# A look-up pass on TensorE for one in five source rows, ahead of the pass of the maxima

## The chip, the cores and the metric

The kernel runs on one core of a Trainium2 chip. The metric is the device time of one execution in microseconds (us). Engines are named as the profile names them: PE is TensorE (PEld its weight loads), DVE is VectorE, ACT is ScalarE, POOL is GpSimd, SP the queue that issues most DMAs.

## What is computed

Four graph layers run one after the other over the same graph of 3125 nodes and 103125 edges (sorted by destination), each followed by a residual sum and a layer norm. The change belongs to the last layer, L3, an edge-wise attention:

```
w_m = (efeat @ W_msg + b_msg).reshape(E, 16, 16)
w_a = (efeat @ W_attn + b_attn).reshape(E, 16, 16)
h_src = feat[src][:, :, None]
e1 = w_m * h_src
e2 = w_a * h_src
seg_max = segment_max(e2, dst)
ex = exp(e2 - seg_max[dst])
attn = ex / segment_sum(ex, dst)[dst]
out = segment_sum(e1 * attn, dst).sum(axis=1)
```

`feat` is the node table after three layers, 3125 rows of 16 numbers. `feat[src]`, one row for each edge, is what the change obtains in another way.

## The kernel before

**Layout.** The edges lie as 825 columns of 125. Three columns are a group (`G`), five groups (`PARTS`) are a turn of 15 columns (`SLOTS`), and there are 55 turns (`TURNS`) and 275 groups. Because a group can touch two tiles of nodes, the group-wise passes have 300 steps (`STEPS`).

**The passes, in order.** Two look-up passes serve layer L0 (l0a and l0b), one L1, one L2. In each, PE looks up part of the source rows by products of one-hot columns with the node table split into three bf16 parts (`parts`), DVE picks one of 13 candidates from each product by a multiplication with a mask and a sum, and POOL gathers the other rows by indirect DMA. Layer L3 has no look-up. It has the pass of the maxima (300 steps), which makes `seg_max`, and then the pass of the sums (100 turns of three steps).

**The pass of the maxima.** All source rows are gathered by POOL (`gather`, L603 to L614): for each part of a turn it waits until ACT has written the part's indices into `stage`, and issues three indirect DMAs into `ring`, which holds one turn. ACT (L684 to L689, `empty_part`) waits for a part's three DMAs, copies the rows from `ring` into `rows_of` (the ring copy) and the indices of the same part of the next turn into `stage` (the stage copy). One such part is emptied ahead of each of the first 270 steps (L864 to L869); ACT runs one turn, five steps, ahead of the step that uses the rows. The counter `l3_rows` tells DVE how many groups are there.

A step `s` on the other engines: DVE multiplies edge weights with source rows (`a_product`, for step s + 2), scans two halves for the running maximum (`a_scan`, L1376), keeps the last column (`a_carry`) and adds the result of step s - 2 to `Macc` (`a_add`). PE transposes `e2` (L1686), transposes the running maxima back (`a_back`, L1695), makes the edge weights of step s + 3 (L1678) and selects the last edge of each node by a product with `SE` (`a_sum`, L1703). ACT builds `SE` (L851, L855) and copies the maxima that PE has transposed back out of PSUM (L857, L858). So a late ring copy on ACT holds up the copies behind it, these hold up PE's next `a_back`, and PE's order holds up DVE. Everything runs in the order in which it is written; no scheduler moves anything.

## Time and profile before

| | us |
|---|---|
| median of three runs | 5851.93 (5843.58 to 5854.13) |
| the profiled execution, its own time | 5847.16 |
| its span, first to last instruction | 5845.3 |
| pass of the maxima, from the clearing of `Macc` to the copy of the finished maxima | 3171.6 to 4543.7 |
| gathers of the pass (L611) | 825 |

The profiled execution has 1.9 us outside its span and lies 4.8 us under the median. A row of the timeline shows the start of an instruction or of several like it in a row, their time together, the engine, and in brackets the idle time before with what ended it. A row of a line or a group shows a count, the time of one (ns) and the idle time before all of them. Rows of stretches show busy time of each engine and the granted TensorE clock as a share of 2.4 GHz: 1.00 is 2.4 GHz throughout, 0.50 is 1.2 GHz throughout.

### The profile page before, as it was taken

To read this page: it belongs to the slowest core of one execution; us is meant where nothing else is said; L and a number is where in the kernel's file an instruction comes from. 1 tells how busy PE (TensorE), PEld (TensorE's weight loads), DVE (VectorE), ACT (ScalarE), POOL (GpSimd) and SP (SyncE) were. 2 spreads that over 40 slices of the span, in tenths; PEclk is the share of its full clock that TensorE was granted. 3 is DMA by queue.
4 is the path that set the end of the run, shared out by engine and by line. 5 is a ranking of instruction groups with operands and counts; after the bars stand their busy time and mean duration, and the time that the engine had idled before them with its cause. 6 is when DMAs were issued, how large, how long until landed. Compare 5 with 4: busy or idle time off the path is not lost. (4 is left out here: it accounts for less than half of the span.)

```text
span 5845.3 us, 123510 instructions
## 1 busy us (share of the span) xinstructions
PE 4365.7 (75%) x28821; PEld 3131.2 (54%) x28822; DVE 4299.0 (74%) x7439; ACT 2933.5 (50%) x6167; POOL 3401.5 (58%) x2627
## 2 busy tenths in 40 slices
PE   0248885777658888858884777777777899999994
PEld 0246664656545666636663655655556455555552
DVE  4756653555469999956663777777778899999998
ACT  1436653656423333326661555555556455555552
POOL 2047773666457777727773777777772344444442
PEclk9579986888769898869996999999999899999997
DMA  2423332444423333323332333333333122222221
GB/s 85 172 72 91 91 89 60 121 114 120 108 63 79 77 83 79 77 52 88 91 92 61 64 65 65 64 65 65 64 64 67 57 66 66 65 66 65 66 66 25
DMA packets 384233, 451.95 MB, mean 77 GB/s; under 512 B 154895, under 2 KB 316378, under 8 KB 384065
## 3 DMA queue, kind: packets, MB, share of 16 engines
q1 hardware_dynamic: 308710, 429.80, 26.1%
q0 software_dynamic: 73920, 21.42, 5.5%
q8 instruction: 23, 0.38, 0.0%
q10 hardware_dynamic: 1560, 0.18, 0.0%
q14 instruction: 20, 0.16, 0.0%
HBM read 396.47 MB, written 52.05 MB: 77 GB/s over the span
## 5 line engine op out<-in xcount | busy, mean ns | idle before, releaser
L626 POOL DMA_INDIRECT work<-table,work x990 | 1210.0, 1222 | 833.8 <-issue 516.8
L611 POOL DMA_INDIRECT ring<-table,stage x825 | 997.2, 1209 | 325.0 <-issue 324.1
L1605 PE MATMUL bank<-msplit,work 125*128 125x208 bf16 x8910 | 1050.8, 274 | 94.7 <-DVE wide L994 39.7
L1605 PEld LDWEIGHTS bank<-msplit,work 125*128 125x128 bf16 x8910 | 831.3, 106 | 154.2 <-DVE wide L994 40.7
L648 POOL DMA_INDIRECT wide<-x_table,wide x495 | 610.9, 1234 | 322.3 <-issue 136.3
L1376 DVE TENSOR_TENSOR_SCAN work<-work,carry,bank 128x375 f32<-128x375 f32 x600 | 563.5, 981 | 249.8 <-issue 240.0
L672 ACT ACTIVATE wide<-wide 125x240 f32 (+2 forms) x715 | 313.3, 447 | 826.6 <-DVE wide L1017 381.9
L668 POOL TENSOR_TENSOR work<-work 125x768 f32<-125x768 f32 x200 | 364.5, 1823 | 576.7 <-ACT work L880 576.7
L1615 PE MATMUL bank<-wide 125*128 x2700 | 399.7, 200 | 343.4 <-issue 259.7
L994 DVE TENSOR_TENSOR wide<-bank,work 125x416 f32<-125x416 f32 (+1 forms) x825 | 444.8, 544 | 286.5 <-PE bank L1605 279.9
L1615 PEld LDWEIGHTS bank<-wide 125*128 125x128 bf16 x2700 | 261.2, 100 | 571.6 <-issue 507.1
L1754 PE MATMUL bank<-work 125*125 125x512 f32 x1200 | 548.1, 593 | 0.0
L1695 PE MATMUL bank<-ident,work 128*125 128x128 f32 x1800 | 274.0, 289 | 343.2 <-ACT work L672 343.0
L703 ACT ACTIVATE work<-work,lows 125x1125 bf16<-125x1125 bf16 x330 | 388.2, 1224 | 129.7 <-DMA work<-key_dram 121.9
L1703 PE MATMUL bank<-work 125*125 125x256 f32 x1800 | 444.7, 382 | 0.0
L1695 PEld LDWEIGHTS bank<-ident,work 128*125 128x125 f32 x1800 | 220.5, 188 | 404.6 <-ACT work L672 403.9
L999 DVE TENSOR_REDUCE work<-wide 125x32 f32<-125x416 f32 (+1 forms) x825 | 425.4, 532 | 0.0
L1547 PE MATMUL bank<-work,wide 90*128 90x256 bf16 x2475 | 381.0, 300 | 34.4 <-DVE wide L1101 32.8
L707 ACT ACTIVATE work<-work,one_col 125x1125 bf16<-125x1125 bf16 x330 | 388.7, 1226 | 5.4
L1434 DVE TENSOR_TENSOR work<-bank,wide 125x1536 f32<-125x1536 f32 x200 | 350.6, 1753 | 54.8 <-issue 51.6
L880 ACT ACTIVATE work<-work 125x768 f32<-125x768 f32 x200 | 168.6, 843 | 361.3 <-DVE work L1441 361.3
L1703 PEld LDWEIGHTS bank<-work 125*125 125x125 f32 x1800 | 316.7, 189 | 37.5
(251 smaller groups left out, 8208.7 us busy)
## 6 DMA issues: line engine op xcount, KB each, us to landing
wide<-S_dram SPq DMA_DIRECT2D x240, 480.0 KB, 3.4
work<-pen_dram SPq DMA_DIRECT2D x300, 187.5 KB, 3.3
work<-key_dram SPq DMA_DIRECT2D x165, 281.2 KB, 3.9
work<-in_dst_flat SPq DMA_DIRECT2D x200, 183.1 KB
work<-ef_parts SPq DMA_DIRECT2D x500, 72.5 KB
S_dram<-work SPq DMA_DIRECT2D x60, 480.0 KB, 2.5
wide<-rel_dram SPq DMA_DIRECT2D x55, 468.8 KB, 4.7
ef_parts<-wide SPq DMA_DIRECT2D x330, 58.6 KB
```

The source lines that it names most:

```text
L611: pool.indirect_dma_start(out=ring[:, k, 0:width], out_offset=None, in_=source, in_offset=bass.IndirectOffsetOnAxis(ap=stage[:, k:k + 1].b ...
L626: pool.indirect_dma_start(out=tring[par][:, NT + k, :], out_offset=None, in_=source, in_offset=bass.IndirectOffsetOnAxis(ap=tstage[par][:, ...
L648: pool.indirect_dma_start(out=tring1[par][:, NT1 + k, :], out_offset=None, in_=x_table, in_offset=bass.IndirectOffsetOnAxis(ap=tstage1[par ...
L707: ins = nc.scalar.activation(oh[par][:, m, 0:NT * P], oh[par][:, m, 0:NT * P], ACT.Relu, scale=-1.0, bias=one_col[:])
L994: v.tensor_tensor(picked[j][:, 0:n_of], source, mask[par][:, 2 * j:2 * j + n_of, :].unsqueeze(2).to_broadcast([P, n_of, F, TH]), ALU.mult) ...
L999: ins = v.tensor_reduce(tring[par][:, 2 * j:2 * j + n_of, :], picked[j][:, 0:n_of], X, ALU.add)
L1376: ins = v.tensor_tensor_scan(run_max[sl][:, half, :], rows[sl], bank[:, 2 + half, 0:GE], carry[:, half, ds(g, 1)], ALU.add, ALU.max)
L1605: ins = mm(bank[:, j % 4, c * 256:c * 256 + UW], oh[par][:, m, (2 * j + c) * P:(2 * j + c) * P + 128], parts[:, q, m, :, :].rearrange("p f ...
L1615: ins = mm(acc[:, ds(tile * AW, 3 * F)], Sb[slot][0:P, j * G + k, :], V[:, ds(group * G + k, 1), :, :].rearrange("p c q f -> p (c q f)"), ...
L1695: ins = nc.tensor.transpose(bank[0:P, 4 + k // 2, c0:c0 + 128], run_max[sl][:, half, k * P:(k + 1) * P], ident[:])
L1703: ins = mm(bank[0:P, 6 + sl, 0:FF], SE[sl][:, k, :], run_maxT[sl][:, k, :], start=(k == 0), stop=(k == G - 1))
L1754: ins = mm(bank[0:P, 5 + sl, :], SB[sl][:, k, :], EP[sl][:, k, :, :].rearrange("p i w -> p (i w)"), start=(k == 0), stop=(k == G - 1))
```

## The change

After the third layer norm and before the clearing of `Macc` a new pass stands, of 11 rounds. A round looks up the last part (three columns) of each of five turns in a row, 15 columns, so that the 11 rounds make 165 of the 825 columns. The pass uses the form of the other look-ups: DVE splits the node table (`split`), clears two buffers of one-hots, and in each round SP loads the key rows (468.8 KB, one buffer), DVE makes mask and one-hots (`m_find`), PE makes 18 products of 208 columns for each of the five parts (`m_look_up`, four pairs of PSUM banks used in turn), and DVE multiplies (`m_mult`) and sums (`m_reduce`) each part straight into `rows_of`. PE and DVE, and SP too, go on to the pass of the maxima when `md` says that all 55 parts are there.

In the pass of the maxima POOL gathers and ACT empties four parts of each turn in place of five; the fourth counts twice in `l3_rows`. The lists of what the other engines do in a step are as they were. The gather waits for nothing but the table in DRAM and ACT's `stage`; ACT's list is the same, parts of turn 0, one part of turn 1, then step 0, which waits for PE.

```diff
+            sp.wait_ge(ev("parts_ready"), 5)
+            with sp.Fori(0, TURNS // PARTS) as it:
+                sp.wait_ge(mo, it + 1)
+                settle(sp)
+                rows_at = ...
+                sp.dma_start(m_row, rows_at.to_broadcast([128, PARTS, GE])).then_inc(mr, 16)
+            sp.wait_ge(md, TURNS + 2 * PARTS)
...
-                    for part in range(PARTS):
+                    for part in range(PARTS - 1):
                         pool.wait_ge(s_part[part], it + 1)
...
-                copy(rows_of[:, ds(col, G), :], ring[:, c:c + G, 0:F]).then_inc(l3_rows, 1)
+                copy(rows_of[:, ds(col, G), :], ring[:, c:c + G, 0:F]).then_inc(l3_rows, 1 + (part == PARTS - 2))
...
-                        empty_part(it * 2 + (half + 1), part, src_i)
+                        if part < PARTS - 1:
+                            empty_part(it * 2 + (half + 1), part, src_i)
                         maxima(it * (2 * PARTS) + step, step % 2)
...
+            split(xn[:])
+            for t in m_ohs:
+                do(v.memset(t.rearrange("p m w -> p (m w)"), 0.0))
...
+            v.memset(nt[2][:], 0.0).then_inc(ev("parts_ready"), 1)
+            def m_find(it, par):
+                v.tensor_tensor(m_masks[par]..., ALU.is_equal).then_inc(mk, 1)
+                dve.wait_ge(mr, it * 16 + 16)
+                for m in range(HALVES):
+                    ins = v.tensor_scalar(m_ohs[par][:, m, 0:MI * P], m_row[0:P]..., lows[:, m:m + 1], None, ALU.is_equal)
+                ins.then_inc(mo, 1)
+            def m_mult(it, par, j):
+                dve.wait_ge(mt, it * PARTS + (j + 1))
...
+                v.tensor_tensor(m_picked[j], source, m_masks[par]..., ALU.mult).then_inc(mp, 1)
+            def m_reduce(it, j):
+                v.tensor_reduce(rows_of[...], m_picked[j], X, ALU.add).then_inc(md, 1)
+            def m_turn(it, par, ahead=True):
+                m_mult(it, par, 0)
+                m_mult(it, par, 1)
+                m_reduce(it, 0)
+                m_mult(it, par, 2)
+                m_reduce(it, 1)
+                if ahead:
+                    m_find(it + 1, 1 - par)
+                m_mult(it, par, 3)
+                m_reduce(it, 2)
+                m_mult(it, par, 4)
+                m_reduce(it, 3)
+                m_reduce(it, 4)
...
+            dve.wait_ge(md, TURNS + 2 * PARTS)
             do(v.memset(Macc, 0.0))
...
+            def m_look_up(it, par, j):
+                if j == 0:
+                    pe.wait_ge(mo, it + 2)
+                freed = {0: 0, 4: 1}.get(j, j + 1 - PARTS)
+                pe.wait_ge(mp, it * PARTS + (freed + PARTS))
+                for c in range(G):
+                    for m in range(HALVES):
+                        for q in range(3):
+                            ins = mm(bank[:, 2 * (j % 4) + c // 2, ...], m_ohs[par]..., parts[:, q, m, :, :]..., ...)
+                ins.then_inc(mt, 1)
...
+            pe.wait_ge(md, TURNS + 2 * PARTS)
```

DVE, between the third layer norm and the pass of the maxima. Before, the clearing of `Macc` (125x6656) follows the layer norm's last product at once:

```order
L1185 TENSOR_TENSOR xn<-xn,nt 125x400
L1356 MEMSET wide 125x6656
L377 TENSOR_LOAD sched
L1367 ISA
L1367 TENSOR_TENSOR work<-bank,wide 125x512
```

Now, at the new pass's start (behind the split), its first instructions, and at its end:

```order
L1373 MEMSET wide 125x1880 x2
L1377 MEMSET nt 125x25
L1380 TENSOR_TENSOR wide<-iota,per_edge 125x195
L1384 TENSOR_SCALAR wide<-wide,lows 125x1875 x2
L1394 TENSOR_TENSOR wide<-bank,wide 125x624 x2
L1398 TENSOR_REDUCE wide<-wide 125x48
```

```order
L1394 TENSOR_TENSOR wide<-bank,wide 125x624
L1398 TENSOR_REDUCE wide<-wide 125x48 x2
L1423 MEMSET wide 125x6656
L383 TENSOR_LOAD sched
L1434 ISA
```

The clearing and the first products of the pass of the maxima now stand behind all 11 rounds.

ACT, in the loop of the pass of the maxima, from one step's `SE` to the next step's first distance. Before, with ring copy and stage copy between the steps, as everywhere:

```order
L855 ACTIVATE work<-work,one_col 125x375
L672 ACTIVATE work<-bank 125x512
L672 ACTIVATE work<-bank 125x256
L672 ISA
L672 ACTIVATE wide<-ring 125x48
L672 ISA
L672 ACTIVATE stage<-src_i 125x3
L102 REGISTER_ALU
L851 ISA
L851 ACTIVATE work<-iota,step_dst 125x125
```

Now, ahead of each fifth step:

```order
L868 ACTIVATE work<-work,one_col 125x375
L685 ACTIVATE work<-bank 125x512
L685 ACTIVATE work<-bank 125x256
L102 REGISTER_ALU
L864 ISA
L864 ACTIVATE work<-iota,step_dst 125x125
```

The two copies are gone there, and stand as before ahead of the other four.

POOL, the loop of the gather, one turn; before:

```order
L606 UNCONDITIONAL_BRANCH
L606 ISA
L611 DMA ring<-table,stage 125x16 x15
L606 REGISTER_ALU
L606 COMPARE_AND_BRANCH
```

and now:

```order
L619 UNCONDITIONAL_BRANCH
L619 ISA
L624 DMA ring<-table,stage 125x16 x12
L619 REGISTER_ALU
L619 COMPARE_AND_BRANCH
```

Three of fifteen gathers are out of each turn.

## Rows read from the trace of the kernel before

**Rows 1.** The page: POOL's busy tenths in 40 equal slices of the span.

```profile
POOL 2047773666457777727773777777772344444442
```

**Rows 2.** Lines L611 and L1376: counts, durations (ns), first and last start.

```profile
L611 POOL DMA_INDIRECT ring<-table,stage x825: 1205/1209/1221, 3179.9 to 4427.2; - x165
...
L1376 DVE TENSOR_TENSOR_SCAN work<-work,carry,bank x600: 962/976/998, 3191.6 to 4538.4; 128x375 f32<-128x375 f32 x150
```

**Rows 3.** Busy time by stretch: l0b, L2's look-up, maxima with and without gathers.

```profile
core 0: us, PE busy (x) PEld busy (x) DVE busy (x) ACT busy (x) POOL busy (x), PEclk, DMA share, GB/s
1000.00:1500.00 500.00, 378.88 (x3072) 304.30 (x3073) 274.55 (x666) 307.45 (x494) 333.60 (x269) 0.82 0.47 117
2640.00:3100.00 460.00, 391.49 (x3484) 308.90 (x3483) 306.05 (x711) 295.90 (x402) 367.60 (x304) 0.96 0.39 92
...
3400.00:3900.00 500.00, 357.92 (x2316) 299.92 (x2314) 367.08 (x661) 296.01 (x884) 399.36 (x331) 1.00 0.35 65
4435.00:4530.00 95.00, 78.47 (x530) 65.88 (x529) 80.37 (x153) 59.98 (x155) 0.00 (x0) 1.00 0.32 70
```

**Rows 4.** Waits from 3400 to 3900: us in total, times, longest.

```profile
ACT wide L672 <- DMA ring<-table,stage: 200.3, 110, 2.3
...
POOL ring L611 <- ACT stage L672: 0.3, 1, 0.3
```

**Rows 5.** Timeline, DVE behind the last gather: scans, two to a step.

```profile
4446.06 1.88 DVE L1376 TENSOR_TENSOR_SCAN work<-work,carry,bank 128x375 f32<-128x375 f32 x2 [1.46 <-issue]
...
4460.95 1.88 DVE L1376 TENSOR_TENSOR_SCAN work<-work,carry,bank 128x375 f32<-128x375 f32 x2 [1.46 <-issue]
```

**Rows 6.** Timeline, ACT there: copies of the maxima with the shorter wait.

```profile
4452.71 0.87 ACT L672 ACTIVATE work<-bank 125x512 f32<-125x512 f32 x2 [0.73 <-PE bank L1695]
```

**Rows 7.** Groups by shape, 3400 to 3900: ring copy and stage copy.

```profile
L672 ACT ACTIVATE wide<-ring 125x48 f32 x110 | 26.7, 243 | 200.3 <-DMA ring<-table,stage 200.3
L672 ACT ACTIVATE stage<-src_i 125x3 int32 x110 | 21.0, 190 | 0.0
```

**Rows 8.** Groups by shape, L2's look-up: DVE's multiplications and sums.

```profile
L994 DVE TENSOR_TENSOR wide<-bank,work 125x416 f32<-125x416 f32 x220 | 129.5, 589 | 74.4 <-PE bank L1605 72.6
L999 DVE TENSOR_REDUCE work<-wide 125x32 f32<-125x416 f32 x220 | 126.6, 575 | 0.0
...
L994 DVE TENSOR_TENSOR wide<-bank,work 125x208 f32<-125x208 f32 x55 | 20.2, 367 | 0.0
L999 DVE TENSOR_REDUCE work<-wide 125x16 f32<-125x208 f32 x55 | 19.7, 358 | 0.0
```

**Rows 9.** Lines L1078 (one-hots of relations) and L1269 (clearing one-hots).

```profile
L1078 DVE TENSOR_SCALAR wide<-wide,pcol x55: 698/709/1122, 1674.1 to 2510.8; 90x1875 bf16<-90x1875 bf16 x55
...
L1269 DVE MEMSET work<- x2: 999/999/999, 324.2 to 325.5; 125x1129 uint32 x2
```

**Rows 10.** Timeline, PE in L2's look-up, at both clock levels.

```profile
2896.90 0.71 PE L1605 MATMUL bank<-msplit,work 125*128 125x208 bf16 x6
...
2898.62 1.24 PE L1605 MATMUL bank<-msplit,work 125*128 125x208 bf16 x12
...
2901.09 2.26 PE L1605 MATMUL bank<-msplit,work 125*128 125x208 bf16 x12
```

**Rows 11.** Timeline, start of L2's look-up: split, first and last; PE's loop entered.

```profile
2588.09 0.58 DVE L1189 MEMSET msplit<- 125x624 uint32 x1 [0.20 <-DVE xn L1185]
...
2593.71 1.48 DVE L1197 CAST msplit<-yn 125x208 bf16<-125x208 f32 x2
...
2625.63 1.72 PE L1605 MATMUL bank<-msplit,work 125*128 125x208 bf16 x9 [5.32 <-DVE wide L994]
```

**Rows 12.** DMA issues from 1660 to 2560: count, KB each, us to landing.

```profile
wide<-rel_dram SPq DMA_DIRECT2D x54, 468.8 KB, 4.7
```

**Rows 13.** Timeline, start of the pass of the maxima: DVE's clearing, PE's first products.

```profile
3171.55 5.61 DVE L1356 MEMSET wide<- 125x6656 f32 x1 [1.34 <-issue]
...
3179.09 0.90 PE L1678 MATMUL bank<-W,work 99*125 99x256 bf16 x3 [17.70 <-DMA work<-ef_parts]
```

More of the change, by code:

```diff
@@ L258, in build @@
         rel_oh = [cut(R, SLOTS * P + 5, dt=BF16) for _ in range(2)]
+        MI = PARTS * G
+        m_x = Carve(big)
+        m_row = m_x(128, PARTS, GE, dt=BF16)
+        m_ohs = [m_x(P, HALVES, MI * P + 5, dt=BF16) for _ in range(2)]
+        m_picked = [m_x(P, G, F, TH) for _ in range(PARTS)]
+        m_masks = [m_x(P, MI, TH) for _ in range(2)]
         cut = Carve(big)
-        cut.at = 0
         xT = cut(F, N)
@@ L351, in build @@
         u_x, u_s, u_val, u_stage, u_sum, u_acc = (sem(f"u_{x}") for x in ("x", "s", "val", "stage", "sum", "acc"))
+        mr, mo, mk, mt, mp, md = (sem(f"m_{x}") for x in ("row", "oh", "mask", "te", "pick", "red"))
         u_hi, u_r1, u_mid, u_r2, u_lo = (sem(f"u_{x}") for x in ("hi", "r1", "mid", "r2", "lo"))
@@ L678, in stage_first @@
             def stage_first(idx):
-                for part in range(PARTS):
+                for part in range(PARTS - 1):
                     c = part * G
@@ L861, in _ @@
             stage_first(src_i)
-            for part in range(PARTS):
+            for part in range(PARTS - 1):
                 empty_part(0, part, src_i)
@@ new lines, in m_mult @@
+            def m_mult(it, par, j):
+                dve.wait_ge(mt, it * PARTS + (j + 1))
+                dve.wait_ge(md, it * PARTS + (j + 1) + PARTS)
+                if j == 0:
+                    dve.wait_ge(mk, it + 1)
+                b = 2 * (j % 4)
+                source = bank[0:P, b:b + 2, :].rearrange("p b w -> p (b w)")[:, 0:G * 256].rearrange("p (g w) -> p g w", g=G)[:, :, 0:UW].rearrange("p g (f t) -> p g f t", f=F)
+                v.tensor_tensor(m_picked[j], source, m_masks[par][:, G * j:G * j + G, :].unsqueeze(2).to_broadcast([P, G, F, TH]), ALU.mult).then_inc(mp, 1)
@@ new lines, in m_reduce @@
+            def m_reduce(it, j):
+                dve.wait_ge(mp, it * PARTS + (j + 1 + PARTS))
+                v.tensor_reduce(rows_of[:, ds(it * (PARTS * SLOTS) + (j * SLOTS + SLOTS - G), G), :], m_picked[j], X, ALU.add).then_inc(md, 1)
+            def m_turn(it, par, ahead=True):
[11 more added lines that the diff above has]
+                m_reduce(it, 4)
@@ L1356, in _ @@
+            n_m = TURNS // PARTS
+            m_find(0, 0)
+            m_turn(0, 0)
+            with dve.Fori(0, (n_m - 3) // 2) as it:
+                for j in range(2):
+                    m_turn(it * 2 + (j + 1), 1 - j)
+            m_turn(n_m - 2, 1)
+            m_turn(n_m - 1, 0, ahead=False)
+            dve.wait_ge(md, TURNS + 2 * PARTS)
             do(v.memset(Macc, 0.0))
@@ L1667, in _ @@
             te_pass("l2")
+            def m_look_up(it, par, j):
+                if j == 0:
+                    pe.wait_ge(mo, it + 2)
[4 more added lines that the diff above has]
+                        for q in range(3):
+                            ins = mm(bank[:, 2 * (j % 4) + c // 2, (c % 2) * 256:(c % 2) * 256 + UW], m_ohs[par][:, m, (G * j + c) * P:(G * j + c) * P + 128],
+                                     parts[:, q, m, :, :].rearrange("p f t -> p (f t)"), start=(m == 0 and q == 0), stop=(m == HALVES - 1 and q == 2))
+                ins.then_inc(mt, 1)
+            pe.wait_ge(ev("parts_ready"), 5)
+            for j in range(PARTS):
+                m_look_up(0, 0, j)
+            with pe.Fori(0, (TURNS // PARTS - 1) // 2) as it:
+                for i in range(2):
+                    for j in range(PARTS):
+                        m_look_up(it * 2 + (i + 1), 1 - i, j)
+            pe.wait_ge(md, TURNS + 2 * PARTS)
             A_w.give(pe)
```

8 lines of the change are left out of this document (added).

## The prediction

> **What bounds the kernel now.** The page's busy slices come first. POOL is at 7 tenths from the 22nd slice to the 30th and falls to 2 in the 31st [rows 1]; the rows of the gather's line put the 825 gathers into that stretch, 3179.9 to 4427.2 [rows 2]. This is nearly all of the pass of the maxima, whose scans run from 3191.6 to 4538.4 [rows 2]. The change touches nothing behind the pass, so only its length and what is put ahead of it count.
>
> The stretches then show who is full. From 3400 to 3900 DVE is busy 367 us of 500, PE 358, ACT 296, POOL 399 [rows 3]; nobody is full, but POOL's gathers follow each other without a pause for work: 824 intervals in 1247.3 us are 1.514 us each, of which 1.21 are busy [rows 2], and in 500 us POOL waited once for indices, 0.3 us [rows 4]. ACT on its side waited 110 times for gathered rows, 200 us in all [rows 4]. A step needs three gathers, 3 x 1.514 = 4.54 us, and 110 steps in 500 us are 4.55. So the gather sets the pace, and ACT hands it on.
>
> What is next is seen behind the last gather. There POOL is idle and DVE is at 80.4 of 95 us [rows 3]. Two scans of DVE four steps apart start at 4446.06 and 4460.95 [rows 5]: 14.89 / 4 = 3.72 us a step. The waits inside that DVE has left there are of the kind "issue" (1.46 us once in a loop turn of two steps [rows 5]), the engine's own loop; ACT and PE wait for DVE's scan. So DVE's own list is the bound under the gather, 0.82 us a step lower.
>
> **The change, part by part.**
>
> *Fewer gathers.* Twelve instead of fifteen per five steps: 12 x 1.514 = 18.17 us, 3.63 us a step. That is below 3.72, by 2%: the gather just leaves the path and DVE takes over. ACT must keep its ring copies, though, in four of five steps, 243 + 190 ns each time [rows 7], and the stretch of rows 5 has none of them. Lower bound of a step: 3.72. Upper bound: the copies lie on the path whole, 3.72 + 0.8 x 0.43 = 4.07. The shorter of the waits that ACT has there before its copies of the maxima is 0.73 us [rows 6], more than 0.43, so they fit into it. I take 3.74 for the 270 steps with gathers, near the lower end, since POOL at 98% will now and then be late. First scan to last, 299 intervals: 270 x 3.74 + 29 x 3.72 = 1118, and some 5 us for a start with PE at the lower clock, 1123. Before: 3191.6 to 4537.5 (the last scan pair starts 0.9 before 4538.4), 1346. **Gain 223.**
>
> *The start of the pass.* Before, the first scan came 20.0 us after the clearing of Macc began (3171.55 [rows 13], 3191.6 [rows 2]), because the second product waited for the ring. Now the rows of turn 0 lie there. What remains is the load of the edge features, which SP issues only after the new pass, just as DVE begins to clear: PE's first products came 7.5 us after the clearing's start (3179.09 [rows 13]); products, transposes and second product add some 6. First scan 13.5 after: **gain 6.5.** That load costs nothing more because the clearing (5.61) covers most of it as before.
>
> *The new pass.* It is serial: PE and DVE do nothing else, and the pass of the maxima waits for its end. Beside it only POOL works, and not for long. ACT empties turn 0, one part of turn 1, and then stands at step 0, which waits for PE. So POOL gathers 12 + 12 + 3 = 27 of its 660, 41 us, and stops. Terms:
> - split: 2588.09 - 0.2 to 2593.71 + 1.48 [rows 11], 7.3;
> - two clearings of 1880 words, from 999 ns for 1129 [rows 9], up to 1.66 each, 3.6 with gaps;
> - key rows, 468.8 KB: a load of that size landed in 4.7 [rows 12], 5.0 with its issue;
> - two comparisons of 1875 at 0.709 [rows 9], 1.4.
>
> Then the rounds. PE: six products take 0.71 and twelve 1.24 [rows 10], so six more cost 0.53, and 90 take 7.9. DVE: from 208 to 416 elements a multiplication grows from 367 to 589 ns and a sum from 358 to 575 [rows 8]; at 624 that gives 0.81 and 0.79, less the overlap of 0.08 with the next instruction 1.45 for a part, 7.25 for five. With mask and comparisons (1.55) DVE has 8.8 us of work a round. They overlap, but not at the seam: the first part of a round goes into the banks that the fifth part of the round before still holds, so PE starts when DVE has multiplied that one. DVE then has two sums left (1.45) against PE's 18 products and their way (1.8), waits some 0.5, and 0.8 more for the second part; from the third on it lags behind PE. Sum 10.3 us, with PE idle for about 2.5 of it. The key rows of the next round were asked for a round earlier and are hidden (4.7 against 10.3).
>
> Whether PE keeps its clock is open. The granted clock was 0.96 in L2's look-up, 0.82 in l0b, which is the same look-up with more waits in it, and 1.00 in the pass of the maxima [rows 3]. At the lower level, 1.2 GHz, twelve products take 2.26 in place of 1.24 [rows 10], 18 some 1.5 more. If the first two parts of every round, which stand behind PE's idle time and which DVE waits for, ran so, a round would be 10.3 + 3.0 = 13.3; I take 11.0, a fourth of the way, since L2's look-up is the nearest row. In the Trainium skill, the page "TensorE: Matmul & The Clock Gate", section "A second HAM failure mode: psum-queue depth-cycling", says that PE which cycles through banks and idles a little between groups of products swings between the two levels all the time; l0b's 0.82 agrees, and L2's 0.96 hardly does. By that rule a round would be 13.3 or more.
>
> First round at the lower clock: 14.3. A standstill as PE met when it first entered the loop of L2's look-up, 5.32 [rows 11]: 5.3 (nothing, if the code is there in time). Nine rounds at 11.0: 99.0. The last has no comparisons for a next: 9.4, and its two sums 1.5. All: 7.3 + 3.6 + 5.0 + 1.4 + 14.3 + 5.3 + 99.0 + 9.4 + 1.5 = **147 lost.** With rounds of 10.3 it is 140, with 13.3 it is 170.
>
> *At no cost.* 110 copies fewer on ACT; they lay beside other waits. SP's wait for the end of the new pass has only the first feature loads behind it, and those are not needed earlier.
>
> Sum against the profiled execution: 5847.2 + 147 - 6.5 - 223 = 5764.7, so **5765 us**. That execution lies 4.8 under the median of its runs, which I leave in the range.
>
> **The rivals.**
> 1. *The new pass at 1.2 GHz throughout.* A round is 15.6 + 1.9 at the seam = 17.5, ten of them 65 us more: 5830. For it: 0.82 in l0b, and 2.5 us of PE idle in every round. Against: even there most of the time was granted at the upper level. 7%. The page named above is the rule behind this rival.
> 2. *ACT's copies lie on the path after all.* Steps of 4.07, 270 x 0.33 = 89 more: 5854, no change. For it: the waits of ACT in rows 6 are small and every late copy delays PE's next transposes. Against: 0.73 is above 0.43. 5%.
> 3. *Slower: the gather still sets the pace.* If the four parts of a turn come in steps of 4.54 each and POOL can't use the fifth step to get ahead (because nothing is staged for it then), five steps take 4 x 4.54 + 3.72 = 21.9, 4.38 a step, 270 x 0.64 = 173 more: 5938. The gain pays for the new pass only while a step is under 3.74 + 82.5 / 270 = 4.05; from there the change is a loss. Against: four parts lie staged ahead, and in rows 4 POOL practically never lacked indices. 5%.
> 4. *The change does nothing for the steps and only adds its pass* is the far end of 3 (steps of 4.54, 6000 us), under 1%.
>
> **How the numbers follow.** My own case has 83%, by its bounds 5736 (round 10.3, steps 3.66 through quicker loop turns) to 5810 (round 13.3, steps 3.82). To reach eight in ten with the rivals' share the range is 5728 to 5825. About 0.2% (12 us) is what a measurement of this kernel tells from no change. Faster by more: my case and most of rival 1, 0.89; the same: rival 2, 0.05; slower: rivals 3 and 4 and the worse half of 2, 0.06.
>
> **What would show it.** In the profile after: scans of the pass of the maxima 1123 us from first to last, 3.7 a step, while POOL stays over 75% busy and ACT's wait for ring DMAs is small (right), or still tens of us per 500 (rival 3). The same step time with and without gathers would show that DVE is the bound; longer steps with gathers, ACT waiting for nothing, rival 2. The clearing of Macc should begin some 147 us later than before, at about 3319, with products of 208 columns in 55 sets of 18 ahead of it; the granted clock of that stretch tells the round's length, 0.9 or so for 11 us, 0.5 for 17.5. POOL should stand still for most of that stretch after 27 gathers. If it did not, or the pass of the sums behind changed by more than a few us, I have missed a link.

## The result and the profile after

The changed kernel takes **5756.4 us** (median, 5751.1 to 5763.2) against 5853.0 for the kernel before beside it (5843.6 to 5858.5): ratio 0.984, 95% interval 0.983 to 0.985, so 97 us faster. The profiled execution is one of 5763.2 us with a span of 5761.4; the span before was 5845.3, 83.9 longer.

In the page's 40 slices POOL [rows 1] now has two holes: the 23rd slice, in which the look-up pass runs, and an earlier end, in the 31st. TensorE's clock stands under POOL's row, in tenths of full speed.

```profile
POOL 2047872666637777726774267777770344444442
...
PEclk9999996888859888878998899999999999999997
```

The gather's line and the scans' line (L624 and L1443 now; they answer to [rows 2]): count, durations in ns, first and last start.

```profile
L624 POOL DMA_INDIRECT ring<-table,stage x660: 1205/1209/1498, 3187.6 to 4321.2; - x165
```

```profile
L1443 DVE TENSOR_TENSOR_SCAN work<-work,carry,bank x600: 961/974/998, 3327.1 to 4453.5; 128x375 f32<-128x375 f32 x150
```

The scans begin 135.5 us later and end 84.9 us earlier. From first to last they take 1126 us in place of 1347. Twenty-seven of the 660 gathers start before the first scan; then POOL stands until 3333.88.

Four stretches, as in [rows 3]: the look-up pass in its first 50 us and after that, the pass of the maxima with gathers and without.

```profile
core 0: us, PE busy (x) PEld busy (x) DVE busy (x) ACT busy (x) POOL busy (x), PEclk, DMA share, GB/s
3190.00:3240.00 50.00, 36.15 (x360) 34.40 (x360) 34.90 (x51) 2.67 (x13) 31.19 (x26) 0.87 0.27 54
3240.00:3312.00 72.00, 57.51 (x630) 55.87 (x630) 61.97 (x90) 0.00 (x0) 0.00 (x0) 1.00 0.16 40
3400.00:3900.00 500.00, 414.44 (x2797) 349.28 (x2797) 420.14 (x799) 335.82 (x1014) 386.76 (x321) 1.00 0.39 77
4340.00:4440.00 100.00, 83.26 (x565) 70.54 (x566) 84.64 (x163) 62.04 (x160) 0.00 (x0) 1.00 0.32 71
```

With gathers DVE is busy 84.0% of the time, without them 84.6%: the two stretches no longer differ. Before they did, 73.4% against 84.6% [rows 3]. The waits from 3400 to 3900 (total, times, longest) say the same. ACT's wait for gathered rows, 200.3 us in [rows 4], is gone from the list, and POOL now waits for ACT.

```profile
ACT work L685 <- PE bank L1783: 159.4, 133, 2.5
...
DVE work L1443 <- issue: 78.3, 66, 1.7
POOL ring L624 <- ACT stage L685: 16.4, 16, 1.9
```

The new pass in the timeline, rows of DVE and PE: its split begins, the key rows have landed and the first comparison starts, the first products (the row ends with the stretch asked for), the last round with the two waits of DVE at its seam (the place where one round follows the other), and then the clearing and the first scan.

```profile
3178.22 0.58 DVE L1203 MEMSET msplit<- 125x624 uint32 x1 [0.20 <-DVE xn L1199]
...
3194.92 1.33 DVE L1384 TENSOR_SCALAR wide<-wide,lows 125x1875 bf16<-125x1875 bf16 x2 [4.69 <-DMA wide<-key_dram]
...
3196.35 3.85 PE L1745 MATMUL bank<-msplit,wide 125*128 125x208 bf16 x23 [27.15 <-DVE wide L1384]
...
3303.81 8.22 PE L1745 MATMUL bank<-msplit,wide 125*128 125x208 bf16 x90 [2.04 <-DVE wide L1394]
...
3305.63 0.81 DVE L1394 TENSOR_TENSOR wide<-bank,wide 125x624 f32<-125x624 f32 x1 [0.46 <-PE bank L1745]
3307.24 0.81 DVE L1394 TENSOR_TENSOR wide<-bank,wide 125x624 f32<-125x624 f32 x1 [0.80 <-PE bank L1745]
...
3315.75 5.61 DVE L1423 MEMSET wide<- 125x6656 f32 x1 [1.45 <-issue]
...
3327.06 1.87 DVE L1443 TENSOR_TENSOR_SCAN work<-work,carry,bank 128x375 f32<-128x375 f32 x2
```

The ledger of the two profiled executions: the layer norm ahead of the pass ended at 3178.02 (3178.22 less the idle 0.20), against 3170.21 before (3171.55 less 1.34 [rows 13]), +7.8, in which the change has no part: in the traces of the experiments below, with the same program ahead of it, it ends anywhere from 3165.9 to 3178.7. From there to the clearing 137.73 us against 1.34, +136.4. From the clearing to the first scan 11.3 against 20.0, -8.7. First to last scan 1126.4 against 1346.8, -220.4. Behind it +1.0. Sum: 7.8 + 136.4 - 8.7 - 220.4 + 1.0 = -83.9, the difference of the spans.

### The profile page after: what moved, and what is told of

It reads as the page before. It is cut to its first block and busy times, and to the rows that moved or that the text cites. A ratio compares the mean times of both kernels' runs of the same rounds, so it can differ in the third digit from the quotient of the medians.

```text
span 5761.4 us, 125531 instructions
## 1 busy us (share of the span) xinstructions
PE 4426.6 (77%) x29811; PEld 3184.7 (55%) x29812; DVE 4362.6 (76%) x7596; ACT 2889.1 (50%) x6056; POOL 3203.4 (56%) x2462
## 5 line engine op out<-in xcount | busy, mean ns | idle before, releaser
L1672 PE MATMUL bank<-msplit,work 125*128 125x208 bf16 x8910 | 1035.8, 271 | 94.0 <-DVE wide L1008 41.0
L624 POOL DMA_INDIRECT ring<-table,stage x660 | 798.4, 1210 | 410.0 <-issue 272.0
L1672 PEld LDWEIGHTS bank<-msplit,work 125*128 125x128 bf16 x8910 | 819.2, 104 | 150.0 <-DVE wide L1008 38.2
L1443 DVE TENSOR_TENSOR_SCAN work<-work,carry,bank 128x375 f32<-128x375 f32 x600 | 562.7, 979 | 177.5 <-issue 173.5
L685 ACT ACTIVATE work<-bank 125x512 f32<-125x512 f32 x600 | 262.0, 489 | 380.9 <-PE bank L1783 380.8
L1774 PE MATMUL bank<-ident,work 125*128 125x125 f32 x1800 | 251.7, 276 | 194.3 <-DVE work L1443 192.5
L1774 PEld LDWEIGHTS bank<-ident,work 125*128 125x128 f32 x1800 | 190.6, 143 | 304.7 <-issue 302.9
## 6 DMA issues: line engine op xcount, KB each, us to landing
wide<-rel_dram SPq DMA_DIRECT2D x55, 468.8 KB, 4.6
```

What stands on the lines that cost most here:

```text
L624: pool.indirect_dma_start(out=ring[:, k, 0:width], out_offset=None, in_=source, in_offset=bass.IndirectOffsetOnAxis(ap=stage[:, k:k + 1].b ...
L685: copy = lambda o, i: nc.scalar.activation(o, i, ACT.Copy)
L1443: ins = v.tensor_tensor_scan(run_max[sl][:, half, :], rows[sl], bank[:, 2 + half, 0:GE], carry[:, half, ds(g, 1)], ALU.add, ALU.max)
L1672: ins = mm(bank[:, j % 4, c * 256:c * 256 + UW], oh[par][:, m, (2 * j + c) * P:(2 * j + c) * P + 128], parts[:, q, m, :, :].rearrange("p f ...
L1774: ins = nc.tensor.transpose(bank[:, 2 + half, k * P:(k + 1) * P], e2[sl][:, k, half * 128:(half + 1) * 128], idn)
```

## The experiments

**The two halves apart.** The four kernels of this part and the next ran once each, and executions of one kernel above differ by up to 15 us, so small differences are read from the traces. First the 12 gathers without the look-up pass, so that a fifth of the source rows is left stale:

```
-            dve.wait_ge(ev("tab"), 4)
-            split(xn[:])
...
-            m_turn(n_m - 1, 0, ahead=False)
```

> The look-up pass is left out and POOL still gathers only four of five parts, so 165 source rows are not right. Theory (the gather set the pace at 4.54 us a step, with twelve gathers a turn DVE's own list sets it at 3.72 to 3.75, and the look-up pass is a plain addition of some 136 us): steps as in the changed kernel, 3.75; the time 136 lower, but the ring must fill again ahead of the first step, 9 us until the first scan and some 13 in the first steps: 5756 - 136 + 22 = 5642. Rival (the steps got shorter because the pass gives POOL a start, not because of fewer gathers): steps drift back towards 4.5, 5800 or more.

Measured: 5641.7 us, 204 under the kernel before beside it (5846.0). Then the pass alone, into a spare buffer, with all 15 gathers kept:

```
-                v.tensor_reduce(rows_of[:, ds(it * (PARTS * SLOTS) + ...
+                v.tensor_reduce(m_spare[:, ds(it * (PARTS * G) + j * G, G), :], m_picked[j], ...
...
-                    for part in range(PARTS - 1):
+                    for part in range(PARTS):
```

> The look-up pass runs and writes into a spare buffer, and POOL gathers and ACT empties all five parts as before the change. Theory: steps of 4.54 as before, the pass adds its 136 us, of which 25 come back because the ring is full when the first step begins: 5853 + 136 - 25 = 5964. Rival (the pass is partly hidden beside the gathers): 5853 + 136 less 50 or more, 5930 or less, with POOL busy all through the pass.

Measured: 5943.4 us, 97 above. That is 20 under the first theory. The rows of DVE at the start of the pass of the maxima, first with the pass alone, then with the gathers alone, show where a part of them went.

```profile
3304.15 5.61 DVE L1423 MEMSET wide<- 125x6656 f32 x1 [1.45 <-issue]
...
3315.48 1.87 DVE L1443 TENSOR_TENSOR_SCAN work<-work,carry,bank 128x375 f32<-128x375 f32 x2
```

```profile
3170.79 5.61 DVE L1363 MEMSET wide<- 125x6656 f32 x1 [1.34 <-issue]
3185.28 0.69 DVE L1374 TENSOR_TENSOR work<-bank,wide 125x512 f32<-125x512 f32 x1 [8.89 <-ACT wide L678]
...
3190.61 1.87 DVE L1383 TENSOR_TENSOR_SCAN work<-work,carry,bank 128x375 f32<-128x375 f32 x2
```

Without the pass DVE waits 8.89 us for ring copies after the clearing, with 12 gathers as with 15, and the first scan comes 19.8 us behind the clearing's start. With the pass it comes 11.3 behind, with 15 gathers as with 12. So the quick start belongs to the pass and not to the fewer gathers. The rest is the lead. The rows of the gather's line up to the first scan count 33 gathers with the pass alone, against 8 in the kernel before:

```profile
L625 POOL DMA_INDIRECT ring<-table,stage x33: 1208/1212/1222, 3175.5 to 3224.1; - x33
```

25 more gathers at 1.514 are 37.9 us. The start took 8.7 us less and the scans 28.9 (1317.9 against 1346.8), 37.6 in all; the 136.4 us of the pass less these are 99, and 97 were measured. Where the gather is the bound, each gather done beside the pass comes off the time.

**Is 12 the right number?** Nine gathers (the rows of one more part left stale), and thirteen (one row fetched twice):

```
-                    for part in range(PARTS - 1):
+                    for part in range(PARTS - 2):
```

> As the changed kernel, but a second part of every turn is neither gathered nor looked up, so those rows are not right: nine gathers a turn, 2.72 us of POOL a step. Theory (DVE is the bound): steps of 3.72, 7 us in all, 5749. Rival 'the gather still sets the pace': steps under 3.4, 5660 or less. Rival 'ACT's copies lie on the path': a fifth of 0.43 us less a step, 23 us, 5733.

```
-                        for k in range(part * G, (part + 1) * G):
+                        for k in range(part * G, (part + 1) * G + (part == PARTS - 2)):
```

> As the changed kernel, with one gather more a turn, into a column of the ring that nobody reads: thirteen gathers, 13 x 1.514 / 5 = 3.94 us a step. Theory (at twelve POOL is just under DVE's 3.72, so that one more makes it the pace again): steps of 3.94, 270 x 0.19 = 51 us more, 5807, and ACT waits for ring DMAs again. Rival 'DVE bounds with room to spare': steps stay at 3.75, 5757.

Measured: 5744.6 and 5794.0 us. Between the 21st scan pair and the 266th a step takes 3.741 us with nine, 3.751 with twelve, 3.900 with thirteen. With nine POOL is busy for only 58% of the stretch, and DVE for 84.5%, hardly more than the 84.0% with twelve:

```profile
3400.00:3900.00 500.00, 417.14 (x2816) 351.71 (x2817) 422.32 (x805) 331.55 (x964) 290.82 (x241) 1.00 0.37 76
```

So at twelve the gather is off the path and DVE is the bound; at thirteen the gather is back (13 x 1.514 / 5 = 3.94). The 3.900 is lower only because POOL starts with a lead: from the 106th pair to the 266th, when the lead is used up, a step takes 3.942. A fifth part fewer was as much as was needed, with 2% to spare.

**The seam of two rounds.** DVE's comparisons go to the end of a round, for the round after next:

```
+                if ahead:
+                    m_find(it + 2, par)
```

> One edit in the look-up pass: DVE makes the comparisons of the round after next at the end of a round, behind its last two reductions, and no longer in the middle of the next round's work. Nothing else is changed. My reading of the trace of the changed kernel: at the seam of two rounds DVE stands 0.46 and 0.80 us for TensorE's banks and TensorE 2.04 us for DVE, because DVE's own list of a round is full and its comparisons stand where the banks are ready. Theory 1 (the seam is DVE's): with the comparisons under the two waits a round falls from 10.35 to about 9.1 us (10.35 less 0.46 and 0.80), TensorE's rest falls to about 0.8 us, and ten rounds give back 11 to 13 us: about 5744. Rival A (DVE's list bounds the round whatever its order): 10.35 as before, 5756. Rival B (the granted clock falls because of the other order): rounds of 12 or more, 5775. Rival C (a round is TensorE's 8.2 us and what its first products wait for): the same gain as theory 1, but with DVE waiting elsewhere.

Measured: 5750.3 us, ratio 0.982 (0.981 to 0.984), an interval that overlaps with that of the changed kernel. The trace is sharper. PE's rounds, three starts in a row (the last row is the last round's first products):

```profile
3267.87 8.22 PE L1747 MATMUL bank<-msplit,wide 125*128 125x208 bf16 x90 [0.99 <-DVE wide L1394]
3277.09 8.22 PE L1747 MATMUL bank<-msplit,wide 125*128 125x208 bf16 x90 [0.99 <-DVE wide L1394]
3286.21 1.96 PE L1747 MATMUL bank<-msplit,wide 125*128 125x208 bf16 x20 [0.90 <-DVE wide L1394]
```

A round is 9.21 us instead of 10.35, and PE's idle time 0.99 instead of 2.13. The 1.14 us are the two waits of DVE at the seam, less two tenths: in the changed kernel's rounds of 10.35 they are 0.64 and 0.71 (at the last seam, shown above, 0.46 and 0.80). From the layer norm's end to the clearing the pass takes 126.4 us instead of 137.7. So a round was bound neither by PE's products nor by the sum of DVE's work, but by the order of DVE's list at the seam. With the new order DVE does not stand between two rounds from the fourth to the last but one, and its own list, 9.2 us, is the bound.

**What DVE's bound is made of.** DVE's loop of the pass of the maxima does four steps in a turn:

```
-            with dve.Fori(0, STEPS // 2 - 2) as it:
-                groups, tiles = groups_of(DVE, it * 2 + 2, 4), tiles_of(DVE, it * 2, 2)
+            with dve.Fori(0, STEPS // 4 - 1) as it:
+                groups, tiles = groups_of(DVE, it * 4 + 2, 6), tiles_of(DVE, it * 4, 4)
```

> One edit: DVE's loop of the pass of the maxima does four steps in a turn instead of two, so that it loads its registers from the schedule twice in four steps instead of four times. No other engine's loop is changed. In the trace of the changed kernel two steps hold 6.22 us of work and then 0.90 or 1.49 us in which DVE is idle by 'issue' while two register loads run (0.42 or 1.00 and 0.53 us); with 9 gathers instead of 12 a step still took 3.741 us, so the gather isn't what sets 3.75. Theory 1 (the loads are part of DVE's bound): DVE alone would need about (2 x 6.22 + 1.2 to 1.5) / 4 = 3.4 to 3.5 us a step; the steps behind the last gather come to that, 3.73 before; and the gather becomes the bound of the others, 12 x 1.514 / 5 = 3.63. Scans 1125 to about 1090 us, 5720. Rival A (the loads hide another limit, a round trip between the engines): 3.73 to 3.75 as before, 5756. Rival B (a load takes longer for more registers, six instead of four): 3.65, half of the gain, 5740.

Measured: **5707.5 us**, ratio 0.975 (0.973 to 0.977), 49 under the changed kernel. The scans take 1078 us, 47 less. The rows to compare are those behind the last gather. First the changed kernel: DVE's scan pairs in two turns of two steps, and DVE's register loads in each (durations in ns, shortest/middle/longest).

```profile
4398.03 1.88 DVE L1443 TENSOR_TENSOR_SCAN work<-work,carry,bank 128x375 f32<-128x375 f32 x2 [0.84 <-issue]
...
4405.79 1.88 DVE L1443 TENSOR_TENSOR_SCAN work<-work,carry,bank 128x375 f32<-128x375 f32 x2 [1.47 <-issue]
...
4412.93 1.88 DVE L1443 TENSOR_TENSOR_SCAN work<-work,carry,bank 128x375 f32<-128x375 f32 x2 [0.85 <-issue]
```

```profile
L383 DVEq TENSOR_LOAD <-sched x2: 359/442/526, 4396.7 to 4397.2; - x2
...
L383 DVEq TENSOR_LOAD <-sched x2: 540/754/968, 4403.8 to 4404.9; - x2
```

Four steps, 4398.03 to 4412.93, are 14.90 us. What the profile calls "issue" ahead of a turn is two register loads from the schedule, 0.36 + 0.53 us or 0.97 + 0.54, and between and behind them some 0.45 us of register and semaphore instructions; the first half us of it all is still covered by the arithmetic. Now the kernel with four steps in a turn:

```profile
4331.38 1.88 DVE L1443 TENSOR_TENSOR_SCAN work<-work,carry,bank 128x375 f32<-128x375 f32 x2 [1.71 <-issue]
...
4345.65 1.88 DVE L1443 TENSOR_TENSOR_SCAN work<-work,carry,bank 128x375 f32<-128x375 f32 x2 [1.71 <-issue]
```

```profile
L383 DVEq TENSOR_LOAD <-sched x6: 343/876/1414, 4329.2 to 4359.2; - x6
```

One idle stretch in four steps instead of two, 14.27 us. That is 3.57 a step and not the 3.4 to 3.5 expected, since the load of six words takes 1.41.

The profiled execution gains 10 us more behind the scans, in the pass of the sums, which the edit does not touch. Waits of DVE at the same line there (total, times, longest), first of the changed kernel, then of this one:

```profile
DVE work L1501 <- issue: 51.8, 97, 0.7
```

```profile
DVE work L1501 <- issue: 41.7, 97, 0.7
```

It is 0.1 us a turn, and it is there in every kernel below that has the unrolled loop. What the edit changes for the loop of that pass is only where it lies in DVE's program; more on this under the lead for the gather.

**Where a load begins.** The next kernel has the four steps, the seam's order too, and lets the load begin at a multiple of four words:

```
-                groups, tiles = groups_of(DVE, it * 4 + 2, 6), tiles_of(DVE, it * 4, 4)
+                groups, tiles = groups_of(DVE, it * 4, 8)[2:], tiles_of(DVE, it * 4, 4)
```

> The changed kernel with DVE's four steps in a turn (5707.5 in its run) and with the comparisons at the end of a round (11.4 us less look-up pass in its run), and one new edit: the register load of the groups reads eight words from a multiple of four instead of six words from two words further. In the trace of the changed kernel the load of four words takes 0.36 us in every other turn, where it begins at a multiple of four words, and 0.97 or more where it begins two words further; in the run with four steps in a turn the six words from two words further take 1.42 us and four words from a multiple of four 0.34. Theory 1 (where a load begins sets its time): the eight words take 0.35 to 0.7 us; DVE's own step falls from 3.57 to about 3.3; the gather holds the steps up to the last gather, those behind it fall to 3.3: 5707.5 - 11 - 9 to 14 = 5682 to 5687. Rival A (a load takes longer for more words, wherever it begins): 1.4 us or more, steps behind the last gather 3.57, 5696.

Measured: 5682.2 us, ratio 0.971 (0.969 to 0.972), as expected in sum, but not in its parts: of the 23.5 us between the two profiled executions the seam is worth 11.4 and the scans 4.7 (9 to 14 were expected), and 7.9 are the earlier end of the layer norm, which no edit touches. The same rows as above:

```profile
4337.37 1.88 DVE L1445 TENSOR_TENSOR_SCAN work<-work,carry,bank 128x375 f32<-128x375 f32 x2 [0.95 <-issue]
...
4350.89 1.88 DVE L1445 TENSOR_TENSOR_SCAN work<-work,carry,bank 128x375 f32<-128x375 f32 x2 [0.96 <-issue]
```

```profile
L383 DVEq TENSOR_LOAD <-sched x4: 342/471/600, 4335.9 to 4350.1; - x4
```

Eight words from a multiple of four take 0.60 us, six words from two words further 1.41. Four steps take 13.52, 3.38 a step. Up to the last gather, though, a step takes 3.596, as with the slower load (3.593), and the wait that the change had removed is back, now as 97 us from 3400 to 3900:

```profile
ACT wide L685 <- DMA ring<-table,stage: 97.4, 73, 3.4
```

From the 106th pair to the 266th, with POOL's lead used up, a step takes 3.633, by 12 x 1.514 / 5 = 3.63. So under DVE's 3.73 the gather really was the next bound.

**A lead for the gather.** POOL stands 105 us in the look-up pass. Here it gathers the first five turns whole in that time, and the pass has ten rounds:

```
-                with pool.Fori(0, TURNS) as it:
-                    for part in range(PARTS - 1):
+                for n_parts, first, last in ((PARTS, 0, WHOLE), (PARTS - 1, WHOLE, TURNS)):
+                    with pool.Fori(0, last - first) as it:
+                        for part in range(n_parts):
```

> One edit: POOL gathers all 15 source rows of the first five turns (25 steps), ScalarE empties these turns while TensorE looks rows up, and the look-up pass does the other 55 turns in 10 rounds instead of 11. In the changed kernel POOL stands 105 us in the look-up pass. Theory 1: a round less, 10 us; POOL's and ScalarE's work of the first 25 steps lies beside the pass and costs it nothing; the steps fall from 3.75 to DVE's own 3.73, up to 6 us: 5740 to 5746. Rival A (POOL's issues and DVE's comparisons share a port: beside a gather the comparisons took 1.61 instead of 1.32 us, and a gather's issue 1.50 instead of 1.21): up to 0.3 us more in each of two comparisons of ten rounds, 6 us given back: 5746 to 5752. Rival B (ScalarE's copies, or the writes of the gathered rows, slow DVE's reductions or TensorE's clock for the whole pass): a round over 11 us, 5760 or more.

Measured: 5779.3 us, ratio 0.987 (0.985 to 0.989): **slower than the changed kernel**, and worse than every case that was written down but the last, whose mechanism it is not. The pass did become shorter, 130.0 us instead of 137.7, with rounds of 10.6. But the steps took 3.842 us, and behind the last gather 3.825, where no gather and no ring copy is left. The scan pairs there, to be held against the rows of the changed kernel:

```profile
4395.12 1.88 DVE L1445 TENSOR_TENSOR_SCAN work<-work,carry,bank 128x375 f32<-128x375 f32 x2 [1.04 <-issue]
...
4403.09 1.88 DVE L1445 TENSOR_TENSOR_SCAN work<-work,carry,bank 128x375 f32<-128x375 f32 x2 [1.66 <-issue]
```

Each "issue" is 0.19 to 0.20 us longer, with the same instructions in the loop. What differs in DVE's program is what stands in front of the loop: one constant round of the look-up pass is missing, 18 instructions as DVE executes them. They were put back as memsets of one column:

```
+            for i in range(18):
+                v.memset(nt[2][:, i:i + 1], 0.0)
```

> The kernel of the run before with the first five turns gathered whole, and one edit: 18 tiny memsets of one column on DVE, about 0.07 us each, in front of the pass of the maxima. That run was slower than the changed kernel (5779 against 5756) although its look-up pass was 8.7 us shorter: the steps took 3.842 us instead of 3.751, 3.825 instead of 3.727 behind the last gather too, where no gather and no copy is left, with the same instructions in DVE's loop. Two of its instructions, the first one after the loop's branch and one behind the register loads, start 0.08 and 0.10 us later in every turn of two steps. DVE executes 18 instructions fewer in front of that loop there than in the changed kernel. Theory 1 (it is where the loop's instructions lie in DVE's program): with 18 instructions put back the loop lies as in the changed kernel, steps fall to 3.73, 3.727 at the end, and the time to about 5779 - 28 + 1.4 = 5750. Rival A (the steps are longer because of the other things that the edit changes: ScalarE's order of copies, POOL's loop, the rows' writes): 3.84 and 3.825 as before, 5780.

Measured: **5747.0 us**, ratio 0.981 (0.980 to 0.983), 32 us less with 18 instructions more, 26 of them in the scans.

```profile
4401.74 1.88 DVE L1447 TENSOR_TENSOR_SCAN work<-work,carry,bank 128x375 f32<-128x375 f32 x2 [0.85 <-issue]
...
4409.50 1.88 DVE L1447 TENSOR_TENSOR_SCAN work<-work,carry,bank 128x375 f32<-128x375 f32 x2 [1.47 <-issue]
```

The idle times are those of the changed kernel, the steps 3.759 and at the end 3.727. So 18 instructions in front of the loop are worth 0.1 us a step. That it is the place of the loop in DVE's program is argued: nothing else differs between the two kernels, and the pass of the sums behind the unrolled loop changed by 0.1 us a turn in the same way. By what mechanism a place costs that, no run here shows. The lead itself brought the round and nothing in the steps, which DVE bounds.

**All together.** The lead is worth something only where DVE is faster than the gather. This kernel joins it to the unrolled loop, the aligned load and the seam, and spreads ScalarE's emptying of the ring as three parts in four steps:

```
+                for step in range(4 * n_part):
+                    if step % 4 < 3:
+                        k = step // 4 * 3 + step % 4
+                        empty_part(it * 3 + (k // n_part + WHOLE), k % n_part, src_i)
+                    maxima(it * (4 * n_part) + step, step % 2)
```

> All edits together: the first five turns gathered whole while TensorE looks up (10 rounds), the comparisons at the end of a round, four steps in a turn of DVE's loop with the aligned register load, and ScalarE's emptying of the ring spread as three parts in four steps instead of four in five, so that the lead of 25 steps is used up slowly: the gather then needs 9 x 1.512 / 4 = 3.40 us a step and no longer 3.63. Theory 1: DVE's own 3.3 and the gather's 3.4 set the step; scans 300 x 3.35 to 3.45 = 1005 to 1035 us (1078 with the unrolling alone); with a round less (10) and the seams (10): 5614 to 5650. Rival A (a third limit stands right behind DVE's loads, the round trip between TensorE, DVE and ScalarE; TensorE's own work is 3.1 us a step): 3.5, 5665. Rival B (the loop's place in DVE's program costs 0.1 us in a step, as in the run with the gathers ahead): 30 us more, 5645 to 5680.

Measured: **5632.2 us**, ratio 0.962 (0.961 to 0.964): 124 under the changed kernel, 220 under the kernel before. From 3400 to 3900:

```profile
3400.00:3900.00 500.00, 458.46 (x3085) 386.35 (x3086) 465.06 (x883) 375.97 (x1102) 399.10 (x331) 1.00 0.43 84
```

A step takes 3.449, by 9 x 1.512 / 4 = 3.40 the gather again, with DVE at 93% and PE at 92% right behind. Two long steps near the last gather, 8.21 and 9.40 us, make up 0.04 of the difference.

**A clearing of POOL's.** Behind its last gather POOL clears the second half of the sums. In the changed kernel's timeline:

```profile
4322.40 5.67 POOL L675 MEMSET wide<- 125x6656 f32 x1
...
4323.79 4.30 DVE L1448 COPY carry<-work 128x2 f32 x1
```

DVE's copy of two columns takes 4.30 us in place of 0.16 and ends as POOL's memset does, 4328.09 and 4328.07. That step takes 7.34 us and the one after next 6.33, 6.2 lost. The memset was cut into eight, in the changed kernel and in the one with all edits:

```
-            nc.gpsimd.memset(big[0:P, (T + 1) * FF:], 0.0).then_inc(ev("half_cleared"), 1)
+            for i in range(8):
+                ins = nc.gpsimd.memset(big[0:P, (T + 1) * FF * (i + 8) // 8:(T + 1) * FF * (i + 9) // 8], 0.0)
+                ins.then_inc(ev("half_cleared"), 1)
```

> The changed kernel with one edit: POOL's clearing of the second half of the sums, one memset of 6656 columns behind its last gather, is cut into eight of 832. In the trace of the changed kernel that memset runs from 4322.40 for 5.67 us, to 4328.07; DVE's copy of the carry, 0.16 us elsewhere, begins at 4323.79 and takes 4.30 us, to 4328.09; the step takes 7.34 us instead of 3.73, and the one after next 6.33 with TensorE at the lower clock: 6.2 us lost. In the kernel before the same copy took 2.38 us. Theory 1 (the copy can't get at the memory while POOL's one instruction runs, and gets in between two): pieces of about 0.7 us, the copy takes at most about 0.9, the two steps fall to 4.5 and 3.7: 5 us less in the scans, 1120 instead of 1125.5; 5751, which the medians can hardly tell from 5756. Rival A (POOL goes first for as long as it has work): the copy waits for all eight, 4.3 us as before, 5756. Rival B (the pieces cost POOL and DVE more than one): 5758.

> The kernel with all edits, and POOL's clearing in eight pieces as well. There the copy of the carry took 6.40 us, up to the end of the memset (4205.22 against 4205.20), and the three longest steps around it 8.21, 9.40 and 5.27 us, of which the first one stands before the memset. Theory 1: the second and the third fall to 4 and 3.5, 7 us less: 5632 - 7 = 5625, scans 1023 instead of 1030. Rival A (the copy waits for all pieces): 5632. Rival B (the long steps belong to the end of ScalarE's loop, where its code for the rest begins, and only fall upon the memset): 5629 at best.

Measured: 5754.4 and 5629.1 us, ratios 0.983 (0.982 to 0.985) and 0.962 (0.961 to 0.964), no change in either. The rows of the first show why.

```profile
4322.33 5.93 POOL L676 MEMSET wide<- 125x832 f32 x8
...
4323.71 4.58 DVE L1450 COPY carry<-work 128x2 f32 x1
```

Eight memsets follow each other as one, and the copy still waits for the last, up to 4328.29 against 4328.26: the theory of the gaps fell, the rival holds. With all edits the copy takes 5.76 us (6.40 in one piece), and the scans 1031.5 (1030.1). The first of the long steps there, 9.10 us, ends 5.6 us before the first piece begins; what makes it long stays open.

## Why the prediction came out as it did

5765 was predicted and 5756 measured. Against the profiled execution, on which the sum was made, the forecast was -82.5 us and the span fell by 83.9; but the layer norm's 7.8, which are none of the change's, lie in that, and without them the change is worth 91.7. The forecast was therefore 9 us too cautious, and that 82.5 and 83.9 lie so close is luck. The terms of the new pass from its first round on were 11 too high, those of the start 2 too small, and the scans' 223 was 220.4.

- **The bound before, the gather: right.** Twelve gathers alone took 204 us off, and thirteen gathers bring the bound back.
- **The next bound, DVE's own list, 3.72: right.** Steps of 3.751 against 3.74, from the first scan pair to the last 1125.5 us against 1123. The total is so near partly by luck: the steps alone were put at 1118, the flat 5 us for a low clock at the start were hardly lost there, and 6.2 were lost at the end, in the two steps at POOL's clearing, which the sum did not have. What the prediction called "the engine's own loop" is mostly register loads.
- **ACT's ring copies, priced at nothing in the middle and at 0.34 a step at worst: nothing.** With nine gathers, and so a copy fewer in five steps, a step is 0.01 shorter. Rival 2 falls.
- **The gather still sets the pace (rival 3): no.** From 3400 to 3900 ACT waits for no gathered row, and POOL waits 16.4 us for ACT where it waited 0.3.
- **The start of the pass: direction right, size short.** 11.3 in place of 13.5: the first products started 5.8 us after the clearing's start and not 7.5.
- **The new pass: 136.4 and not 147.** By terms:

| term | predicted us | measured us |
|---|---|---|
| split, clearings, key rows, comparisons | 17.3 | 18.3 (3178.02 to 3196.35) |
| first round and standstill | 14.3 + 5.3 | 12.2 |
| nine rounds | 99.0 | 95.3 |
| last round and its sums | 10.9 | 11.9 (3303.81 to 3315.75) |
| sum | 147 | 137.7, with the 1.3 that stood there before |

  Three terms make the 11 us. **The standstill, 5.3, did not come, and it was misread.** The row from which it was taken says that PE waited for DVE's L994 [rows 11], and DVE for its part stood in that time for ACT, which the new pass does not need:

```profile
2622.30 0.41 DVE L1013 TENSOR_TENSOR wide<-work,wide 125x240 f32<-125x240 f32 x1 [3.55 <-ACT wide L672]
```

  **The nine rounds at 11.0, "a fourth of the way" to the low clock, were 3.7 too high:** the sum of 10.3 was the value. Rounds are 10.35 from the fourth on, at a granted clock of 1.00. The first is 12.17 and the third 12.28, with products at the lower level for a part of them; the second, at 1.00, is 10.64: DVE's comparisons take 1.62 us in place of 1.32 beside the gathers, which is the difference. The first round, 14.3 in a sum that does not show its working, was 2.1 too high: the granted clock was 0.51 in its first 3.45 us only.
- **The seam** was read rightly from two tables of durations: 0.5 and 0.8 predicted, 0.64 and 0.71 measured at most seams, 0.46 and 0.80 at the last two; PE idle 2.04 to 2.42 against "about 2.5". What the rest costs PE in clock is one round at most. The third round of the changed kernel, granted 0.83, behind idle times of 2.34 and 2.42, and the seventh of the kernel with the lead:

```profile
3219.17 9.87 PE L1745 MATMUL bank<-msplit,wide 125*128 125x208 bf16 x90 [2.42 <-DVE wide L1394]
```

```profile
3261.64 9.87 PE L1747 MATMUL bank<-msplit,wide 125*128 125x208 bf16 x90 [2.41 <-DVE wide L1397]
```

  In every other round behind the first the products take 8.21 or 8.22 in both. In the other traces with this order of DVE's there is one such round, somewhere from the third to the seventh, or none. In the Trainium skill, "TensorE: Matmul & The Clock Gate", section "A second HAM failure mode: psum-queue depth-cycling", PE that cycles through banks with small pauses swings between the two levels. This pass cycles through the banks and pauses 2.1 us in every 10.35, and its clock falls once, which costs 1.7 us, and does not swing; the measurement decides. Rival 1 falls with it.
- **POOL gathers 27 and then stands: right**, 27 before 3333.88. The lead that these give was not counted as a gain. Rightly so, since the gather bounds no longer; with 15 gathers kept it was worth 38 us.

## What to carry to other kernels

Take work off the bounding engine down to the next bound and no further, and find that next bound in a stretch where the bounding engine is idle: here the steps behind the last gather told the new step time to 1%. Then ask what the next bound is made of: idle time of the kind "issue" in a loop was mostly two register loads a turn, and half as many turns were worth 47 us in the scans. When a variant is slower in places that its edit does not touch, compare the same instructions' idle times before blaming the edit.

## What was not expected of the hardware

- **A register load's time depends on where it begins.** Four words of the schedule from a multiple of four took 0.36 us, from two words further 0.97; eight words from a multiple of four 0.60, six from two words further 1.41; two words took 0.53 or 0.54 from either. These are the lengths seen; others were not tried.
- **The place of a loop in an engine's program.** 18 instructions fewer in front of DVE's loop made each turn of two steps 0.2 us longer and the scans 26 (1147.8 against 1122.2), and 18 tiny ones put back took it away. In the pass of the sums a turn of DVE's loop became 0.1 us shorter where the loop ahead of it was unrolled.
- **POOL's memsets hold back DVE's copies.** A copy of 0.16 us took 4.30 beside one memset of 5.67 and 4.58 beside eight of 0.81 in a row. In the Trainium skill, "SBUF — State Buffer", section "SBUF: two separate sides", DVE and GpSimd share a pair of ports that one instruction holds to its end. The single memset agrees with that; with the eight the copy was not let in between two, so cutting the holder up did not help.
- **A gather's issue and DVE's bf16 comparisons slow each other.** Where the first comparisons ran, from 3194.92, the gather that started at 3195.21 took 1.50 us in place of 1.21. The two comparisons of the next three rounds, with gathers beside them, took 1.61 to 1.62 us, and 1.32 from the round after on, with none.
